# A four-layer perceiver kernel: zeros for the small heads laid by two transfers, query weights split first in the third self-attention, first products with high parts first

### What does this kernel compute?

```python
x = x + _L0_xattn_ref(_layernorm(x), ctx_512, ...)   # x0
x = x + _L0_attn_ref(_layernorm(x), ...)             # a0
x = x + _L0_ffn_ref(_layernorm(x), ...)              # f0
...                                                  # x1 a1 f1, x2 a2 f2, x3 a3 f3
```

```python
qh = (q @ Wq.T).reshape(b, sq, 16, 32)               # L2_xattn_ref
kh, vh = split(latent_kv @ Wkv_expand.T)             # 16 heads of 32 each
out = softmax(where(causal, qh @ kh.T / sqrt(32), min)) @ vh
```

```python
Q = (x @ Wq + bq).reshape(b, s, 4, 4, 128)           # L2_attn_ref
K = (x @ Wk + bk).reshape(b, s, 4, 128); V = (x @ Wv + bv).reshape(b, s, 4, 128)
out = softmax(Q @ K.T / sqrt(128)) @ V @ Wo + bo
```

### What was edited?

GpSimd's memsets of `kv` and `kvT` at the end of a1 become two transfers from a small zero tile, issued by GpSimd at the start of a1, and ScalarE waits for their landing in x2. In a2 GpSimd splits the query weight of head h+1 before the output weight of head h-1; before, it was behind it. In a0, f0, x1, x2, a2, a3 and f1 the three terms are taken in the order high x high, low weight x high tokens, high weight x low tokens; the first product of the stage waits for the high parts of the tokens, and for the low parts only ahead of its third group. In a0 and a3 the latent product goes to bank 5 instead of bank 3.

```diff
             def three(out, parts, start=True, stop=True, first=None):
                 for n, (w, a) in enumerate(parts):
+                    if first and n == 2 * KT:
+                        pe.wait_ge(sem("xn_lo"), KT * (before(first, "xsplit") + 1))
                     m = pe.matmul(out, w, a, start=start and n == 0, stop=stop and n == len(parts) - 1)
...
# TensorE, a0 and a3 (x1, x2, a2, f0 and f1 are changed in the same way)
-                                           ((hi, xa_hi), (hi, xf_lo), (lo, xa_hi)) for k in range(KT)])
+                                           ((hi, xa_hi), (lo, xa_hi), (hi, xf_lo)) for k in range(KT)], first=first)
...
-                        from_tokens(3, *chunk(0)).then_inc(sem("latent_ready"), 1)
+                        from_tokens(5, *chunk(0), first=st).then_inc(sem("latent_ready"), 1)
...
-                pe.wait_ge(sem("xn_lo"), KT * (before(st, "xsplit") + 1))
+                if st == "a1":
+                    pe.wait_ge(sem("xn_lo"), KT * (before(st, "xsplit") + 1))
+                else:
+                    pe.wait_ge(sem("xn_hi"), KT * (before(st, "xsplit") + 1))
...
# TensorE, x2 (f0 and f1 alike)
-                pe.wait_ge(sem("xn_lo"), KT * (before("x2", "xsplit") + 1))
+                pe.wait_ge(sem("xn_hi"), KT * (before("x2", "xsplit") + 1))
+                pe.wait_ge(sem("xn_lo"), KT * before("x2", "xsplit") + 2)
...
# ScalarE, x2
-                    act.wait_ge(sem("cleared"), 2)
+                    for i in range(2):
+                        act.wait_ge(sem(f"cleared{i}"), 16)
...
# GpSimd, a1
             def clear():
-                for t in (kv, kvT):
-                    pool.memset(t[:, :], 0.0).then_inc(sem("cleared"), 1)
+                z = zerob[:, :].bitcast(F32)
+                for i, t in enumerate((kv, kvT)):
+                    pool.dma_start(t[:, :].rearrange("p (n c) -> p n c", c=256),
+                                   z[:, None, :].broadcast_to([P, B * NK * DC // 256, 256])
+                                   ).then_inc(sem(f"cleared{i}"), 16)
...
                 if raw_parts(st):
                     pool.wait_ge(sem("x_added"), TT * STAGES.index(st))
                     raw_part(0)
+                    if st == "a1":
+                        clear()
...
                 if st == "a1":
-                    clear()
                     int8_weights()
...
# GpSimd, a2
+                query_weights(1)
                 for h in range(1, H):
-                    query_weights(h)
+                    if h + 1 < H:
+                        query_weights(h + 1)
                     if h >= 2:
                         output_weights(h - 1)
```

More of the change, by code:

```diff
@@ L767, in open_acc, with three @@
                     pe.matmul(acc[t][:, :], zerob[:, 0:P], zerob[:, :], start=True, stop=False)
-            def three(out, parts, k=None, start=True, stop=True):
+            def three(out, parts, start=True, stop=True, first=None):
                 for n, (w, a) in enumerate(parts):
+                    if first and n == 2 * KT:
+                        pe.wait_ge(sem("xn_lo"), KT * (before(first, "xsplit") + 1))
                     m = pe.matmul(out, w, a, start=start and n == 0, stop=stop and n == len(parts) - 1)
@@ L853, in head @@
                     three(bank[4][:, :], [(w[:, k * P:(k + 1) * P], a[:, k, :]) for w, a in
-                                          ((wq1_hi, xr_hi), (wq1_hi, xf_lo), (wq1_lo, xr_hi)) for k in range(KT)]
-                          ).then_inc(sem("first_ready"), 1)
+                                          ((wq1_hi, xr_hi), (wq1_lo, xr_hi), (wq1_hi, xf_lo)) for k in range(KT)],
+                          first=st if h == 0 else None).then_inc(sem("first_ready"), 1)
                 def big(h):
@@ L1023, in roped, with from_tokens @@
                 mask = maskb[:, int(ATTN[st]["mask"] == "causal"), None, :].broadcast_to([P, TT, P])
-                def from_tokens(b, hi, lo):
+                def from_tokens(b, hi, lo, first=None):
                     return three(bank[b], [(w[:, k * P:(k + 1) * P], a[:, k, :]) for w, a in
-                                           ((hi, xa_hi), (hi, xf_lo), (lo, xa_hi)) for k in range(KT)])
+                                           ((hi, xa_hi), (lo, xa_hi), (hi, xf_lo)) for k in range(KT)], first=first)
                 def from_latent(b, hi, lo, c=(c_hi, c_lo)):
@@ L1205, in query @@
                     three(bank[b], [(w[:, k * P:(k + 1) * P], a[:, k, :]) for w, a in
-                                    ((wq2_hi, gx_hi), (wq2_hi, xf_lo), (wq2_lo, gx_hi)) for k in range(KT)]
-                          ).then_inc(sem("q_ready"), 1)
+                                    ((wq2_hi, gx_hi), (wq2_lo, gx_hi), (wq2_hi, xf_lo)) for k in range(KT)],
+                          first=None if g else "x2").then_inc(sem("q_ready"), 1)
                 def scores(h):
@@ L1292, in grouped, with from_tokens @@
                 mask = maskb[:, 0, None, :].broadcast_to([P, TT, P])
-                def from_tokens(b, hi, lo):
+                def from_tokens(b, hi, lo, first=None):
                     return three(bank[b], [(w[:, k * P:(k + 1) * P], a[:, k, :]) for w, a in
-                                           ((hi, gx_hi), (hi, xf_lo), (lo, gx_hi)) for k in range(KT)])
+                                           ((hi, gx_hi), (lo, gx_hi), (hi, xf_lo)) for k in range(KT)], first=first)
                 def keys(g):
                     pe.wait_ge(sem("wr_lo"), n0 + g + 1)
-                    from_tokens(4 + g, wgrp_hi[g % SLOTS], wgrp_lo[g % SLOTS]).then_inc(sem("k_ready"), 1)
+                    from_tokens(4 + g, wgrp_hi[g % SLOTS], wgrp_lo[g % SLOTS],
+                                None if g else "a2").then_inc(sem("k_ready"), 1)
                 def values(k):
@@ L1369, in out @@
                     m.then_inc(sem("out_done"), 1)
-                pe.wait_ge(sem("xn_lo"), KT * (before("a2", "xsplit") + 1))
+                pe.wait_ge(sem("xn_hi"), KT * (before("a2", "xsplit") + 1))
                 pe.wait_ge(sem("x_added"), TT * STAGES.index("a2"))
@@ L1399, in weight, with product @@
                     return [w_hi[w], w_lo[w]] if split else [w_hi[w]]
-                def product(b, parts):
-                    terms = [(parts[0], xh), (parts[0], xl)] + [(p, xh) for p in parts[1:]]
+                def product(b, parts, first=False):
+                    terms = [(p, xh) for p in parts] + [(parts[0], xl)]
                     for n, (w, x_part) in enumerate(terms):
+                        if first and x_part is xl:
+                            pe.wait_ge(sem("xn_lo"), KT * (before(st, "xsplit") + 1))
                         for k in range(KT):
@@ L1413, in gate @@
                         pe.wait_ge(sem("silu_done"), f0 + i)
-                    product(0, parts).then_inc(sem("gate_ready"), 1)
+                    product(0, parts, first).then_inc(sem("gate_ready"), 1)
                 def up(i, first=False):
@@ L1434, in down @@
                     m.then_inc(sem("down_done"), 1)
-                pe.wait_ge(sem("xn_lo"), KT * (before(st, "xsplit") + 1))
+                pe.wait_ge(sem("xn_hi"), KT * (before(st, "xsplit") + 1))
+                pe.wait_ge(sem("xn_lo"), KT * before(st, "xsplit") + 2)
                 if st == "f1":
@@ L1817, in latent @@
                         act.wait_ge(sem("clatT_ready"), 2)
-                    copy(c_hi, bank[3], "c_hi")
-                    copy(cT, bank[3], "latent_got")
+                    b = 3 if st == "a1" else 5
+                    copy(c_hi, bank[b], "c_hi")
+                    copy(cT, bank[b], "latent_got")
                     if st != "a1":
@@ L2457, in latent_low @@
                     dve.wait_ge(sem("c_hi"), c0 + n)
-                    if b == 3:
+                    if b != 2:
                         dve.wait_ge(sem("latent_got"), before(st, "latent") + 1)
@@ L2509, in roped @@
                 else:
-                    latent_low(c_lo, 3, c_hi, 1)
+                    latent_low(c_lo, 5, c_hi, 1)
                     rope(0)
@@ L2936, in roped_ahead, with clear @@
                 output_weights(st, 0)
+            def clear():
+                z = zerob[:, :].bitcast(F32)
[3 more added lines that the diff above has]
+                                   ).then_inc(sem(f"cleared{i}"), 16)
             def roped(st):
@@ L2983, in roped @@
                 output_weights(st, H - 1)
-            def clear():
-                for t in (kv, kvT):
-                    pool.memset(t[:, :], 0.0).then_inc(sem("cleared"), 1)
             def grouped():
```

### What does the profiler show before the change?

The page is one execution under the profiler, slowest core; times in us unless marked ns, Lnnn a source line. Parts: engine busy times, 40 slices in busy tenths (PEclk is TensorE's granted clock), DMA queues, the critical chain, the costliest instruction groups (busy, mean ns, idle before and its releaser), DMA issues. The chain is left out here.

```text
span 2631.7 us, 35204 instructions
## 1 busy us (share of the span) xinstructions
PE 2355.0 (89%) x13163; PEld 1958.4 (74%) x13173; DVE 1623.4 (62%) x2601; ACT 1135.9 (43%) x2046; POOL 1060.2 (40%) x770
## 2 busy tenths in 40 slices
PE   7999998998989999997997777788569999988996
PEld 6899976886867689986886556676338999867872
DVE  5677726554237777754877786433653777447776
ACT  3566722433333366653443343333113666533432
POOL 2455513543437655532554692222000555224430
PEclk9999998999999999999998888899879999999997
DMA  7422221221332312133332640111023121323320
GB/s 260 166 81 81 94 69 38 68 62 54 95 139 91 104 49 81 65 114 109 103 113 66 204 136 29 37 53 48 8 121 139 61 69 65 139 87 99 96 73 17
DMA packets 85851, 235.61 MB, mean 90 GB/s; under 512 B 8787, under 2 KB 26195, under 8 KB 77376
## 3 DMA queue, kind: packets, MB, share of 16 engines
q1 hardware_dynamic: 75472, 186.82, 21.4%
q0 software_dynamic: 10224, 46.69, 5.3%
HBM read 211.43 MB, written 22.05 MB: 89 GB/s over the span
## 5 line engine op out<-in xcount | busy, mean ns | idle before, releaser
L2850 POOL TENSOR_TENSOR arena<-arena 128x1024 f32<-128x1024 f32 x192 | 364.2, 1897 | 512.6 <-DVE arena L2261 512.6
L772 PE MATMUL bank<-arena_r 128*128 128x256 f32 (+1 forms) x2731 | 443.7, 307 | 4.0 <-POOL arena_r L2914 2.5
L772 PEld LDWEIGHTS bank<-arena_r 128*128 128x128 f32 x2731 | 365.8, 189 | 24.2 <-issue 4.8
L1570 ACT ACTIVATE arena_r<-bank 128x512 fp32r<-128x512 f32 x446 | 262.8, 594 | 222.2 <-PE bank L939 169.7
L2364 DVE TENSOR_TENSOR arena_r<-bank,arena_r 128x512 fp32r<-128x512 f32 x384 | 263.4, 686 | 38.5 <-ACT arena_r L1570 37.8
L1570 ACT ACTIVATE arena<-banks 128x512 f32<-128x512 f32 (+1 forms) x261 | 148.3, 569 | 266.2 <-PE banks L772 80.8
L772 PE MATMUL banks<-arena_r,kv_r 128*128 128x512 f32 x768 | 256.1, 414 | 1.3 <-DVE arena L2317 1.3
L772 PE MATMUL banks<-arena_r 128*128 128x512 f32 (+1 forms) x917 | 238.2, 398 | 13.7 <-DVE xnT_r L2245 5.6
L1588 ACT ACTIVATE arena<-banks,arena 128x1024 f32<-128x1024 f32 x192 | 214.4, 1117 | 76.7 <-DVE arena L2257 76.7
L2257 DVE TENSOR_REDUCE arena<-banks 128x1 f32<-128x1024 f32 x192 | 234.6, 1222 | 2.6 <-PE banks L772 1.0
L939 PE MATMUL bank<-const,arena 128*128 128x128 f32 x1536 | 229.6, 272 | 5.1 <-DVE kvT_r L2252 2.4
(11 more groups left out here) (311 smaller groups left out, 4480.4 us busy)
## 6 DMA issues: line engine op xcount, KB each, us to landing
arena_r<-kvx SPq DMA_DIRECT2D x32, 1024.0 KB, 5.0
kvx<-arena_r SPq DMA_DIRECT2D x8, 2048.0 KB, 7.0
wo<-in_o_a SPq DMA_DIRECT2D x64, 256.0 KB, 2.6
wq_pair<-in_o_x SPq DMA_DIRECT2D x48, 320.0 KB, 3.9
wq<-in_q_a SPq DMA_DIRECT2D x48, 256.0 KB, 2.7
wq_pair<-in_q_x SPq DMA_DIRECT2D x16, 704.0 KB, 4.2
wq_pair<-in_q_x SPq DMA_DIRECT2D x8, 1216.0 KB, 5.6
arena<-in_q_x SPq DMA_DIRECT2D x8, 1216.0 KB, 5.5
```

What stands on the lines that cost most here:

```text
L772: m = pe.matmul(out, w, a, start=start and n == 0, stop=stop and n == len(parts) - 1)
L1570: act.activation(out, in_, ACT.Copy).then_inc(sem(name), 1)
L2850: pool.tensor_tensor(probs[n % 4], probs[n % 4], xinv[n % 4].broadcast_to([P, LK]), ALU.mult).then_inc(sem("normed_x"), 1)
```

### How fast was the old version?

| what | value |
|---|---|
| median time of 3 runs | 2625.69 us |
| the profiled execution: its own time, its span | 2633.46 us, 2631.7 us |
| granted TensorE clock, mean over the span | 0.954 |
| TensorE matmul busy | 2355.0 us, 89% |
| VectorE busy | 1623.4 us, 62% |
| ScalarE busy | 1135.9 us, 43% |
| GpSimd busy | 1060.2 us, 40% |
| the two memsets of `clear` (128x8192 f32 each) | 6.92 and 6.93 us |
| TensorE idle until the normed tokens, 8 stage starts | 58.2 us, the longest 14.0 us |
| a 2048 KB load in x1 (`kvx<-arena_r`), issue to landing | 7.0 us |

### What happened to the run time?

New time over old: 0.9858, so faster.

The changed kernel takes 2594.6 us (median of 4 runs, 2592.15 to 2599.61) against 2626.74 us before (4 runs, 2624.89 to 2634.54); the ratio is 0.9858, with a 95% interval of [0.9828, 0.9888]. (Ratios here are estimated from the runs and are not quotients of the two medians; that quotient is 0.9878 and lies inside the interval.) The forecast was 2592 us, between 2582 and 2606. The profiled execution took 2593.68 us, with a span of 2591.8 us at a mean granted clock of 0.953 (0.954 before). Lines of the changed kernel carry new numbers: L772 is now L775, L2914 is L2927, L2245 is L2258, L2492 is L2505, L1343 is L1351, L1352 is L1360, L2206 is L2219.

A forecast was written before the change was run, and what follows sets the result against it. TensorE was taken to wait for another engine in all three changed places, so what is removed lies on the path. Sum: 2625.7 - 9 - 24 - 4 + 3 = 2592 us, 8 times in 10 between 2582 and 2606.

The forecast's parts named there:

- Third self-attention: In the third self-attention, splitting the query weight's low part ahead of the output weight's ends TensorE's 14 waits: 24 us saved.
- the output weight's low part would be covered: In the third self-attention, the output weight's low part, ready at the same time as before, is covered by the query product.
- End of the second self-attention: At the end of the second self-attention, without the memsets the last residual follows the last product: 9 us saved.
- The path from the last product on: End of the second self-attention: about 4 us from last residual to first transpose, so 4.6 us of TensorE's gap remain.
- First products with high parts first: At seven stage starts, one subtraction of 0.69 us leaves TensorE's wait, some regained by a later wait: 4 us saved.
- Cost of the two transfers: In the second self-attention, 8 MB of writes, some 28 us of transfer, may delay weight loads and GpSimd's parts: 3 us back.
- the way to a slower time that was named: If issuing 1 KB pieces held GpSimd 60 us, the self-attention would start 42 us later: about 2631 us; slower had chance 0.03.

### Why was the prediction right, and which of its terms were off?

The main cause of the gain is the order in which GpSimd splits the weights in the third self-attention. The query weight's low part stood behind that of an output weight, whose high part came 3 us later (ready at 1758.1 against 1755.0 us in one pass), and TensorE waited for it once in each pass of a head, 23.8 us in 14 waits. With this order alone turned, the wait is 0.6 us, the stage takes 176.0 us instead of 202.0, and the kernel takes 2611.16 us against 2636.21, a ratio of 0.9919 [0.9892, 0.9946] (estimated from the runs, not the quotient of the medians). The second cause is that two long memsets no longer run beside VectorE's work at the end of the second self-attention: with the transfers alone the ratio is 0.9965 [0.9944, 0.9987]. The whole change has 0.9858 [0.9828, 0.9888].

*Third self-attention: 24 us were forecast from the waits, and the stage shrank by 27.* The step was right, and its size was short by 3 us, since the waits that TensorE's profile lists count only idle time. A pass went from 10.05 to 7.96 us, 2.1 us, while a wait was at most 1.8 us. Before, the query products started 2.85 us after the mixing of 1.06 us had started (1760.75 against 1757.90 us); after, 0.81 us (1741.93 against 1741.12 us), so that they begin while the mixing is still recorded as running. That overlap of 0.25 us stands in no wait. The forecast that the output weight's low part would be covered held too: in the pass shown in the profile after it is ready at 1742.7 us, and the output product starts at 1744.8.

*End of the second self-attention: 9 us were forecast, on the reading that the memsets hold a small multiply of VectorE that the residual stands behind.* The multiply fell from 10.08 to 0.18 us and TensorE's gap from 13.99 to 5.12 us (4.6 were forecast). The path from the last product on was sized 0.5 us too short: 0.17 us to the start of the last residual, 0.67 us for it and 4.29 us from its end to the first transpose. The stage as a whole shrank by 7.3 us, as 1.6 us were lost at its start, where the granted clock was 0.50 instead of 0.71 for 6 us. That it is the memset that holds VectorE was tested by two more kernels. With the memsets cut into 16 pieces each at the same place, the multiply took 11.92 us and ended with the last piece; the kernel kept its time (0.9991 [0.9975, 1.0006]). With the memsets moved to the idle start of the stage, the last multiply took 0.18 us, but the first small one of the norm took 13.19 us instead of 0.17, and nothing was gained (1.0012 [0.999, 1.0033]). So in these runs neither the length of one memset nor its place decided, but that memsets ran while such an instruction of VectorE was due. The Trainium skill, in SBUF — State Buffer, section "Who interferes with whom", states that a tensor-scalar of VectorE can take a port pair that it shares with GpSimd, that whoever issues first has it for the whole instruction, and that a tensor-reduce on trn2 never contends. The traces agree on the two kinds of instruction: the reductions beside the memsets took 0.23 and 0.19 us, as long as without them. On how long the loser waits they differ by GpSimd's work: between 25 memset pieces of 0.47 us VectorE did not get in once, and there the measurement decides; beside GpSimd's subtractions a small tensor-scalar was held to the end of one only (the lines are in the last section). Why memsets hold longer is not shown.

*First products with high parts first: 4 us were forecast.* TensorE's waits at the stage starts fell from 11.5 to 6.9 us in the whole change, so the idle time went as forecast. That part alone has a ratio of 0.9993 [0.9977, 1.0008], 2 us with an error of 4: whether the rest was regained by later waits, as the forecast allowed for, is not settled. In both kernels that have the new order the fourth cross-attention took 3 to 5 us more than in the five that do not, behind a load that came late; whether the order causes that is open.

*Cost of the two transfers: 3 us were allowed for late weight loads and late GpSimd work; this was the step that missed in kind.* The second transfer landed 33 us after its issue (28 were estimated for both), and two weight loads beside them took 8.8 and 9.9 us instead of 2.6 and 2.9. The loads were late as allowed for, but TensorE's waits behind them stayed within 0.1 us. What did cost was another thing: while GpSimd issued the first transfer, for 1.73 us, the first tensor-scalar of the norm took 1.08 us instead of 0.17 and ended with that issue. TensorE's gap at this stage's start grew from 7.3 to 8.2 us, with the transfers alone as in the whole change. Here are the lines of the timeline of the changed kernel:

```profile
1216.21 1.73 POOL L2955 DMA_DIRECT2D kv<-zerob  x1
...
1216.85 1.08 DVE L2216 TENSOR_SCALAR veps<-mv 128x4 f32<-128x4 f32 x1
...
1217.92 1.70 POOL L2955 DMA_DIRECT2D kvT<-zerob  x1
1217.96 0.17 DVE L2195 TENSOR_SCALAR rstd<-veps 128x4 int32<-128x4 int32 x1
```

So the way to a slower time that was named, GpSimd held by issuing for up to 60 us, came to 3.4 us of issue in 18 us of idle time.

By the ratios the three parts alone sum to 21 + 9 + 2 = 32 us and the whole change has 37 (29 to 45); by the medians they sum to 39 and the whole has 32. So the parts make up the whole within the noise and no closer. That the time of 2594.6 us came so near the forecast 2592 is in part luck: the third self-attention gave 3 us more than forecast, the end of the second was partly lost again at its start, and two cross-attentions moved by 5.4 us down and 4.2 us up without a term in the sum. The first of these moves comes from one profiled execution to another (the third cross-attention took 106.8 to 114.3 us in the five kernels that keep its old order of terms), so the profiles alone would not have split the sum finer than that.

### What carries over to other kernels?

Where one engine prepares operands for another in program order, put first what can start first: an in-order engine that waits for a late input holds back a ready one behind it (23.8 us here), and the wait shows at the consumer under the name of the preparing engine. Where a VectorE instruction of a few columns lasts microseconds, look at what GpSimd does until it ends: in the two ways tried here, cutting long GpSimd memsets kept the hold and moving them moved it, while a transfer did the work of one memset with 1.7 us of issue. A gain read from a wait is not exact: 23.8 us of waits gave 27 us where the products around them then overlapped, and a gap shorter by 8.9 us gave 7.3 where the start of the stage was slower.

### What did the runs show of the hardware that was not expected?

GpSimd memsets that follow each other closely hold a tensor-scalar of VectorE through all of them: 11.92 us across about 25 memsets of 0.47 us, and 13.19 us across two of 6.9 us. GpSimd tensor-tensors that follow as closely do not. In the kernel before, ahead of the third self-attention, two small tensor-scalars were each held to the end of one subtraction, and VectorE got its turn between two:

```profile
1666.03 1.27 POOL L2914 TENSOR_TENSOR kvT_r<-wg,kvT_r 128x512 fp32r<-128x512 f32 x1 [70.01 <-ACT kvT_r L1570]
...
1666.67 0.65 DVE L2203 TENSOR_SCALAR veps<-mv 128x4 f32<-128x4 f32 x1
1667.25 1.26 POOL L2914 TENSOR_TENSOR kvT_r<-wu,kvT_r 128x512 fp32r<-128x512 f32 x1
1667.35 1.19 DVE L2182 TENSOR_SCALAR rstd<-veps 128x4 int32<-128x4 int32 x1
```

They end at 1667.32 and 1668.54 us, the subtractions at 1667.30 and 1668.51, and unheld they take 0.17 us each. The issue of a transfer by GpSimd holds it as well (1.08 us instead of 0.17), to the end of that issue and not beyond: when the second issue, of 1.70 us, began 0.04 us ahead of the next small instructions, they took 0.16 to 0.17 us each, the first of them the step of the norm that a subtraction held for 1.19 us above. Why the second issue held none is not shown. A transfer of 4 MB in pieces of 1 KB from one tile on the chip to another ran at about 270 GB/s (the rate in the stretch from 1220.5 to 1232.5 us was 272 to 274).
